# Turning row tiles and softmax weights by DMA instead of on TensorE in a four-layer graph network

**Trace summary.** The page is one execution under the profiler, slowest core; times in us unless marked ns, Lnnn a source line. Parts: engine busy times, 40 slices in busy tenths (PEclk is TensorE's granted clock), DMA queues, the critical chain, the costliest instruction groups (busy, mean ns, idle before and its releaser), DMA issues.

```text
span 2286.9 us, 42015 instructions
## 1 busy us (share of the span) xinstructions
PE 2204.5 (96%) x16753; PEld 1227.5 (54%) x16753; DVE 1662.2 (73%) x2827; ACT 1018.8 (45%) x1649; POOL 952.7 (42%) x1438
## 2 busy tenths in 40 slices
PE   7899999999999999999999999999999999999967
PEld 4355555555555555555555555555555555555534
DVE  4686777877687776777877687776777877687765
ACT  3444444444354534444444354534444444354433
POOL 4253444435354353434435354353434435354341
PEclk9899999999999999999999999999999999999988
DMA  5200001000000100000000000100001000000000
GB/s 166 97 1 19 20 7 32 1 26 14 19 20 1 38 2 19 19 7 32 2 26 13 19 19 1 38 1 19 20 6 33 1 25 14 19 20 1 19 1 19
DMA packets 26370, 49.13 MB, mean 21 GB/s; under 512 B 3520, under 2 KB 3520, under 8 KB 26176
## 3 DMA queue, kind: packets, MB, share of 16 engines
q1 hardware_dynamic: 26176, 46.45, 6.2%
HBM read 29.66 MB, written 16.78 MB: 20 GB/s over the span
## 4 chain that ended last, share of the span: by engine, by line
PE 80%; DVE 11%; ACT 4%; issue 2%; POOL 1%; DMA 0%; SPq 0%; DVEq 0%; ACTq 0%; POOLq 0%
PE bank_p L272 48%; PE bank_b L272 15%; DVE pt_lo L1091 4%; PE bank_s L440 4%; PE bank_b L330 2%; PE bank_w L448 2%; PE bank_b L374 2%; ACT pt_hi L730 2%; PE bank_w L461 2%; PE bank_b L356 1%; PE bank_w L464 1%; DVE bn L957 1%; DVE work L1112 1%; DVE x_late L1116 1%; PE bank_w L413 1%
## 5 line engine op out<-in xcount | busy, mean ns | idle before, releaser
L1349 POOL TENSOR_SCALAR var_eps<-mean_var 128x1 f32<-128x1 f32 x320 | 78.1, 244 | 809.3 <-DVE mean_var L960 806.0
L1367 POOL TENSOR_TENSOR work<-work,row_max 128x512 f32<-128x512 f32 x128 | 133.4, 1042 | 193.1 <-DVE row_max L1078 191.3
L1091 DVE SCALAR_TENSOR_TENSOR pt_lo<-bank_w,pt_hi 64x512 f16<-64x512 f32 x256 | 176.3, 689 | 41.0 <-ACT pt_hi L730 37.2
L1352 POOL TENSOR_TENSOR rstd<-var_eps,neg_half 128x1 f32<-128x1 f32 x320 | 190.3, 595 | 26.6
L272 PE MATMUL bank_p<-ht_a_hi,Q_hi 128*128 128x512 f16 x512 | 196.5, 384 | 3.3 <-DVE ht_a_lo L971 3.0
L272 PE MATMUL bank_p<-ht_a_lo,Q_hi 128*128 128x512 f16 x512 | 196.4, 384 | 0.0
L1046 DVE SCALAR_TENSOR_TENSOR q_lo<-bank_p,bias_q,q_hi 64x512 f16<-64x512 f32 x128 | 95.5, 746 | 138.6 <-ACT q_hi L702 137.7
L272 PE MATMUL bank_p<-ht_a_hi,Q_lo 128*128 128x512 f16 x512 | 196.1, 383 | 0.0
L272 PE MATMUL bank_p<-ht_a_hi,K_hi 128*128 128x512 f16 x512 | 194.2, 379 | 1.3 <-DVE q_lo L1049 0.8
L272 PE MATMUL bank_p<-V_hi,ht_a_hi 128*128 128x512 f16 x512 | 194.1, 379 | 0.0
L272 PE MATMUL bank_p<-ht_a_lo,K_hi 128*128 128x512 f16 x512 | 194.0, 379 | 0.0
(11 more groups left out here) (171 smaller groups left out, 6005.7 us busy)
## 6 DMA issues: line engine op xcount, KB each, us to landing
x_in<-in_x_dram SPq DMA_DIRECT2D x64, 256.0 KB, 2.6
out_dram<-x_late SPq DMA_DIRECT2D x64, 256.0 KB, 2.0
x_mid<-in_L_gnn_weight_dram SPq DMA_DIRECT2D x1, 1024.0 KB, 8.1
x_late<-in_L_gnn_Wq_dram SPq DMA_DIRECT2D x1, 1024.0 KB, 10.5
work<-in_L_gnn_Wk_dram SPq DMA_DIRECT2D x1, 1024.0 KB, 12.6
x_mid<-in_L_gnn_Wv_dram SPq DMA_DIRECT2D x1, 1024.0 KB, 10.0
x_late<-in_L_gnn_w_qkv_dram SPq DMA_DIRECT2D x1, 1024.0 KB, 5.1
work<-in_L_gnn_w_qkv_dram SPq DMA_DIRECT2D x1, 1024.0 KB, 7.4
```

The costliest lines, as they stand in the source:

```text
L1091: sub = dve.scalar_tensor_tensor(out=pt_lo[k, t % 2, :, k], scalar=PS, in1=pt_hi[k, t % 2, :, k], in0=bank_w[J_PT[t] % 2][k, :].rearrange( ...
L1352: pool.tensor_tensor(rstd[:, L, t:t + 1], var_eps[:, L, t:t + 1], neg_half[:, :], ALU.pow)\
L1367: pool.tensor_tensor(heads, heads, row_max[:, t, :].unsqueeze(2).broadcast_to((P, H, N)), ALU.subtract).then_inc(sub_ready[L], 1)
```

**Starting point.**

| | before |
|---|---|
| time, median of 3 runs (lowest to highest) | 2286.68 us (2284.45 to 2286.94) |
| the profiled execution: its time, its span | 2288.65 us, 2286.9 us |
| mean granted TensorE clock | 0.988 |
| busy share: TensorE, VectorE, ScalarE, GpSimd | 96%, 73%, 45%, 42% |
| chain that ended last: TensorE, VectorE, ScalarE | 80%, 11%, 4% |
| DMA bytes of the program | 49.13 MB |

**Task.**

```python
h = relu(layernorm(x)); x = x + norm_adj @ (h @ W0) + b0                       # layer 0
h = relu(layernorm(x)); q, k, v = h @ Wq.T, h @ Wk.T, h @ Wv.T                 # layer 1
rel = adj.T * (q @ k.T); x = x + (rel / norm(rel, axis=2)) @ v
h = relu(layernorm(x)); q, k, v = split(h @ w_qkv)                             # layer 2, 8 heads of 64
o = softmax(mask(q @ k.T / 8)) @ v @ w_proj + b_proj
x = x + o + (layernorm(o) * gamma + beta)
h = relu(layernorm(x)); q, k, v = h @ Wq + bq, h @ Wk + bk, h @ Wv + bv        # layer 3, 8 heads of 64
x = x + softmax(q @ k.T / 8 + mask) @ v
```

**Modification.** The normed rows of layers 1, 2 and 3 are split into halves while they are still rows (`h16`), and the softmax weights too (`prow`, with zeros off the diagonal). One transposing DMA, issued from SyncE, then turns both halves of a row tile into `ht`. The weights of layer 2 go by one such transfer of 128 rows a tile, those of layer 3 by two of 64 rows. The turns on TensorE and the reads of their banks are gone. The banks of PSUM become three rings: two of three banks (`bank_p`, `bank_b`) and one of two (`bank_z`, for scores and attended values). The four lists are put in a new order with a fourth stage, in which the first steps of the next group (n) start ahead. A cut of the diff:

```diff
+        h16 = sb("h16", [P, 2, 2, D], F16)
+        ht = [sb(f"ht{i}", [P, 2 * NC, ROWS], F16) for i in range(2)]
+        prow = sb("prow", [P, 2, 2, NJ, 2 * B2, N], F16)
+        pt = sb("pt", [P, 2, 2, 2, NJ, P], F16)
-        bank_w = [bank("bank_w0"), bank("bank_w1")]
-        bank_s = [bank("bank_s0"), bank("bank_s1")]
-        bank_p = [bank("bank_p0"), bank("bank_p1")]
-        bank_b = [bank("bank_b0"), bank("bank_b1")]
+        bank_z = [bank(f"bank_z{i}") for i in range(2)]
+        bank_p = [bank(f"bank_p{i}") for i in range(3)]
+        bank_b = [bank(f"bank_b{i}") for i in range(3)]
...
 @block.sync
+            def turn_rows(L, g, t):
+                sp.wait_ge(hl_ready[L], 4 * g + t + 1)
+                sp.dma_start_transpose(ht[g % 2][:, :, t * P:(t + 1) * P],
+                                       h16[:, t % 2, :, :].rearrange("p s d -> p (s d)")).then_inc(ht_in[L][t], 16)
+            def turn_weights(L, g, t):
+                sp.wait_ge(prow_lo, 8 * g + (4 if L == 3 else 0) + t + 1)
...
+                if L == 2:
+                    sp.dma_start_transpose(pt_pairs[t % 2].rearrange("p s j b r q -> p (s j b) (r q)"),
+                                           prow[:, t % 2, :, :, :, :].rearrange("p s j b k -> p (s j b k)"))\
+                      .then_inc(pt_in[t], 16)
+                    return
+                for r in range(2):
+                    sp.dma_start_transpose(pt[:, t % 2, r, :, :, :].rearrange("p s j (b q) -> p (s j b) q", b=B2),
+                                           prow[r * HD:(r + 1) * HD, t % 2, :, :, :, :]
+                                           .rearrange("p s j b k -> p (s j b k)")).then_inc(pt_in[t], 16)
...
 @block.tensor
-            def turn1(g, t):
...
-            def turn(L, g, t):
-                dst = w_bank(w_turned(L, g) + t, t)
-                pe.wait_ge(h_ready[L], 4 * g + t + 1)
-                for c in range(NC):
-                    mm = pe.transpose(dst[:, c * P:(c + 1) * P], h_a[:, t % 2, c * P:(c + 1) * P], ident[:, :])
-                mm.then_inc(w_done, 1)
-            def turn_weights(L, g, t):
...
             def query(L, g, c):
                 dst = p_bank(g, J_Q[L] + c)
                 if c == 0:
-                    pe.wait_ge(w_lo_s, w_turned(L, g) + NT)
+                    for t in range(NT):
+                        pe.wait_ge(ht_in[L][t], 16 * (g + 1))
...
 @block.scalar
+                    act.activation(h[:, t % 2, :], src[:, t, :], ACT.Relu, **norm)
+                    act.activation(h16[:, t % 2, 0, :], src[:, t, :], ACT.Relu, **norm).then_inc(h_ready[L], 1)
...
 @block.vector (layer 3; layers 1 and 2 on @block.gpsimd with a subtraction)
-            def turn_lo(L, g, t):
...
+            def rows_lo(L, g, t):
+                dve.wait_ge(h_ready[L], 4 * g + t + 1)
+                lo(h16[:, t % 2, 1, :], h_a[:, t % 2, :], h16[:, t % 2, 0, :], hl_ready[L])
             def weights_lo(L, g, t):
...
+                dve.tensor_tensor(prow[:, t % 2, 1, :, 0:4:3, :], weights_of(work, t), prow[:, t % 2, 0, :, 0:4:3, :],
+                                  ALU.subtract).then_inc(prow_lo, 1)
```

More of the change, by code:

```diff
@@ L183, in gnn_kernel @@
         h_ready = [sem(f"h_ready{i}") for i in range(4)]
+        hl_ready = [None] + [sem(f"hl_ready{i}") for i in range(1, 4)]
+        ht_in = {L: [sem(f"ht_in{L}_{t}") for t in range(NT)] for L in (1, 2, 3)}
         xb0_ready = sem("xb0_ready")
@@ new lines, in body @@
+            def body(gn, gb, ga, gp):
+                n, b, a, p = gn is not None, gb is not None, ga is not None, gp is not None
+                if a:
+                    turn_rows(2, ga, 1)
+                if is_group(ga, 0):
+                    load_weights(9)
+                if b:
+                    load_rows(gb, 2)
+                if is_group(gb, 0):
+                    load_bias0()
+                if a:
+                    turn_rows(2, ga, 2)
+                    turn_rows(2, ga, 3)
+                if p:
+                    turn_weights(3, gp, 0)
+                    turn_weights(3, gp, 1)
+                    turn_weights(3, gp, 2)
+                    turn_weights(3, gp, 3)
+                    store_rows(gp, 0)
+                    store_rows(gp, 2)
+                if is_group(ga, 0):
+                    load_weights(10)
+                if is_group(gb, 0):
+                    load_weights(2)
+                    load_weights(1)
+                    load_biases()
+                if p:
+                    store_rows(gp, 1)
+                    store_rows(gp, 3)
+                if is_group(gb, 0):
+                    load_weights(3)
+                if a:
+                    turn_weights(2, ga, 0)
+                    turn_weights(2, ga, 1)
+                if b:
+                    turn_rows(1, gb, 1)
+                if a:
+                    turn_weights(2, ga, 2)
+                if b:
+                    turn_rows(1, gb, 0)
+                if a:
+                    turn_weights(2, ga, 3)
+                if b:
+                    turn_rows(1, gb, 2)
+                    turn_rows(1, gb, 3)
+                if is_group(gb, 0):
+                    load_weights(4)
+                if a:
+                    turn_rows(3, ga, 0)
+                if is_group(gb, 0):
+                    load_weights(5)
+                if a:
+                    turn_rows(3, ga, 1)
+                    turn_rows(3, ga, 2)
+                if is_group(gb, 0):
+                    load_weights(6)
+                    load_weights(8)
+                if is_group(gn, 0):
+                    load_weights(0)
+                if is_group(gb, 0):
+                    load_weights(7)
+                if a:
+                    turn_rows(3, ga, 3)
+                if n:
+                    load_rows(gn, 1)
+                    load_rows(gn, 0)
+                if b:
+                    turn_rows(2, gb, 0)
+                if n:
+                    load_rows(gn, 3)
@@ L261, in _ @@
+            for i in range(-1, GROUPS + 2):
+                body(*stages(i))
             for t in range(NT):
@@ new lines, in project2, with body @@
+                pe.wait_ge(z_read, NZ * g + Z_A[2] + t + 1)
+                weights_here("P2", g, t)
+                rows_product(dst, "P2", halves(g), t).then_inc(p_done, 1)
+            def body(gn, gb, ga, gp):
+                b, a, p = gb is not None, ga is not None, gp is not None
+                if p:
+                    value(3, gp, 2)
+                    value(3, gp, 3)
+                if a:
+                    query(2, ga, 0)
+                if p:
+                    attend(3, gp, 0)
+                if a:
+                    query(2, ga, 1)
+                if p:
+                    attend(3, gp, 1)
+                if a:
+                    query(2, ga, 2)
+                if p:
+                    attend(3, gp, 2)
+                if a:
+                    query(2, ga, 3)
+                if b:
+                    adj0(gb, 0)
+                    adj0(gb, 1)
+                if p:
+                    attend(3, gp, 3)
+                if a:
+                    key(2, ga, 0)
+                    key(2, ga, 1)
+                if b:
+                    adj0(gb, 2)
+                    adj0(gb, 3)
+                if a:
+                    key(2, ga, 2)
+                    key(2, ga, 3)
@@ L500, in body @@
                     scores(2, ga, 1)
-                    value(2, ga, 0)
                 if b:
@@ L519, in body @@
-                if b:
-                    turn1(gb, 0)
-                if a:
-                    project2(ga, 0)
-                    attend(2, ga, 2)
-                if b:
-                    turn1(gb, 1)
-                if first:
+                    scores(2, ga, 2)
+                if b:
+                    proj0(gb, 2)
+                if a:
+                    value(2, ga, 0)
+                    scores(2, ga, 3)
+                    value(2, ga, 1)
+                    value(2, ga, 2)
+                    value(2, ga, 3)
+                    attend(2, ga, 0)
@@ L541, in body @@
                     multiply_m1(3)
+                    turn_v1()
                 if a:
+                    attend(2, ga, 1)
+                    project2(ga, 0)
+                    project2(ga, 1)
+                    attend(2, ga, 2)
+                    attend(2, ga, 3)
+                    project2(ga, 2)
                     project2(ga, 3)
-                if first:
-                    turn_v1()
-                    conv_m1()
                 if b:
-                    for t in range(3):
-                        query1(gb, t)
@@ L581, in body @@
-                for t in range(2):
-                    if a:
-                        key(3, ga, t)
-                    if b:
-                        out1(gb, t + 2)
-                if a:
+                    value1(gb, 2)
+                    value1(gb, 3)
+                    out1(gb, 0)
```

(196 more changed lines are left out.)

986 lines of the change are left out of this document (442 added, 544 removed).

**Estimate beforehand.** The prediction took TensorE, busy 96% of the span, as the bound: 2287 us less 141 for turns, less 20 of old idle time, plus 30 of new waits, about 2156; it predicted 2155 us, range 2095 to 2275.

**After the run.** Faster: a run takes 4.0% less time than it did.

The kernel after takes 2194.39 us (median of 4 runs, 2189.19 to 2198.03) against 2286.73 us for the kernel before, also measured in four runs. The ratio is 0.9597, with a 95% interval of 0.9573 to 0.962, so it is 4% faster.

The account below looks back on a forecast made before the run.

Parts of the forecast that it names:

- A turn is not hidden behind anything: TensorE's queue: turns follow products and score tiles with no gap, so each 0.44 us turn counts toward the end.
- At 73% busy VectorE has room: VectorE loses reads of PSUM and, at 73% busy, was taken to have room; no time was put on it.
- ScalarE had room: ScalarE gains a second activation per row tile; at 45% busy it was said to have room.
- The size of the turns: Turns taken off TensorE: 320 tiles of four at 0.44 us each, 141 us less.
- 30 us of new waits against 20 us won back: TensorE's waits: 30 us added by transfer latency, 20 us regained from 45 us of idle time ahead of the turns.
- The ends: First and last groups: named among the places where the 30 us of new transfer waits would arise.
- The strongest way to the other side: DMA queue: turning transfers seven times slower than plain ones, about 2,500 us of queue, time about 2,550 us; slower's chance 0.20.
- a sixth: Share of the span for 117 MB of added transfers on the 16 DMA engines, 358 us at the plain rate.
- The deeper rings: Three-deep rings of PSUM banks: may give back part of 45 us of idle time ahead of turns; 20 us counted.

**Why the prediction was right, and where it was not.**

**The outcome and its main cause.** The change was forecast to bring the kernel from 2287 to 2155 us; it took 2194.4 us, inside the forecast range of 2095 to 2275 and 39 us above its centre. The main cause of the 4% is that two queues got shorter together. TensorE lost the turns, 8.9 us of work in each group of 135.7 us, and VectorE's busy time fell from 100.1 to 92.6 us a group. There one operation of 128 partitions took the place of two reads of half banks at each tile of softmax weights (95.4 us in all against 176.3), and GpSimd took over the low halves of the row tiles of layers 1 and 2; against that stands a new short operation on the row sums of the softmax (37.8 us in all). In the old kernel neither queue alone was enough: with three of four turns of the normed rows left out it took 2286.9 us, no less than before; with only VectorE's lower halves of these rows cut, 14 us less; with both, 46 us less. In the new kernel both are needed too. With the turns put back on TensorE and all else as after, the kernel took 2275.3 us, 81 of the 92 us lost. With 7.4 us a group of VectorE operations put back it took 2272.65 us, 78 us lost; most of these operations stood ahead of the weights' transfers, and up to 17 of the 78 us are a lower clock, so it is not the price of VectorE's load in any place. The two losses together exceed the gain of 92 us: with either queue long again, most of the gain is gone.

**"A turn is not hidden behind anything" was wrong for the old kernel.** It was read from a chain of waits in which turns and products followed each other with no gap, and from TensorE's 96%. But three of four turns of the normed rows taken out of the old kernel won nothing (2286.9 us): TensorE's time fell by 24 us in a stretch of 1136 us and its idle time rose by the same, in waits for VectorE. Ahead of one of the long waits VectorE was busy for 7.84 of 7.98 us. A chain shows one longest path and says nothing about a second that is nearly as long.

**"At 73% busy VectorE has room" is the step whose reasoning failed.** The 73% are a mean over the span. Around layer 2's attended values VectorE was busy 30.6 of 35 us, and at the turn of a group 15.7 of 17 us. Cutting only its lower halves for the row tiles in the old kernel gave 14 us; cutting these and the turns gave 46 us. The forecast came out on the right side because the change relieved VectorE too. The prediction knew that VectorE would lose reads, but its sum did not need it, so here it was lucky. ScalarE had room, as said, and its busy time even fell from 1018.8 to 977.3 us.

**The size of the turns was right.** 320 tiles at 0.44 us were 141 us. TensorE's work fell by 8.9 us a group, 143 us in 16 groups, and by 157 us over the whole span, ends included. It has 1,280 matmuls less, which are exactly the turns.

**"30 us of new waits against 20 us won back" was mis-sized by 38 us, in the new waits.** Idle time in a group rose from 1.8 to 4.8 us, a net 48 us in 16 groups where 10 had been put (66 us over the whole span). The old waits ahead of the turns did go with the turns: 13.9 of the 15.1 us of idle time in a stretch of 1136 us, about 27 us in 16 groups, where 20 had been put. The new waits are what is left of the sum, about 75 us where 30 had been put. The ends, which the forecast feared for, cost nothing in sum: the start is 3 us later and the end 5 us shorter. The waits are for the most part at the attended values, which need the softmax weights (32 of 41 us in that stretch): with their transfers left out from the second group on the kernel took 2133.2 us, 61 us less, and the waits at the attended values went from 56.0 to 2.4 us. Row transfers, 192 of them with 3.1 us to landing, made TensorE wait three times in the whole program. The difference is the chain: a row tile has long products between it and its use, while the weights of a tile go through a buffer of two, so that 1.2 to 1.9 us of issuing and 4.4 us of landing stand between the softmax of one tile and the weights of the next but one.

**The strongest way to the other side did not come.** Turning transfers were forecast to be dangerous at seven times the plain cost. They cost twice as much: 162 GB/s of the 16 engines' time against 328 GB/s for the plain ones. They took 725 us, a third of the span and not a sixth. The whole queue's 39.5% is a mean as well: in a stretch of 17 us in which TensorE waits for the weights of layer 3, the DMA engines were 81% busy, and SyncE issued eight transfers in 15.26 us without a pause. So the waits at the weights are shown to come from the transfers, but what share of them is issuing, rate or landing was not tried.

**The deeper rings alone did not win the time, but the new order stands on them.** With rings of two and the new order the kernel took 2495.3 us, 301 us more, with waits for VectorE's reads of value and query banks. With the turns put back all the rest of the change is worth 11 us net. How the gain would divide between order, rings and VectorE's load was not tried; the old order with rings of three could not be built, since all eight banks were taken.

**One transfer of 128 rows instead of two of 64 matters.** With layer 2's weights also sent in halves, the bytes the same, the kernel took 2270.8 us, 76 us more. The Trainium skill, "DMA: Bandwidth & Descriptors", section Rules for kernel authors, says that two transfers to disjoint halves of the partitions serialize and advises one of 128 partitions. The 76 us agree with the advice; whether the two transfers serialize no run here shows, only that SyncE is held about 1.85 us for each, whole or half. One transfer a tile for layer 3 was not tried; its product takes the weights as the stationary operand and wants them in another layout.

**What to carry to other kernels.**

A queue that is 96% busy may have a twin. Before pricing work taken from the busiest engine, look at the busy time of the second one in short stretches: where it is near 90% in one of them, removing the first engine's work alone may bring nothing, and a change that relieves both is worth far more than either half. When work is moved from an engine to DMA, count the buffers between producer and transfer: row tiles with long products behind them hid 3 us to landing here, while the softmax weights with their two buffers made TensorE wait in every group. Look at the DMA engines in short stretches too: 39.5% on average was 81% there.

**What the runs showed of the hardware.**

- A turning transfer from SBUF to SBUF moved 157 to 162 GB/s by the time its packets took on the 16 engines, against 328 GB/s of the plain transfers of the kernel before. The Trainium skill, "Advanced Engine Details and Errata", section X-Bar Transpose (TRN2), has such transfers as fast as regular ones; the measurement differs, for float16 tiles of 128 x 1,024 (rows), 128 x 2,048 and 64 x 2,048 (weights). The turning transfers went in packets of 249 bytes on the mean (471,040 of them), the plain ones in packets of 1,775 bytes. The rates hold for the sum over the program and not for one transfer alone.
- Issuing one took SyncE 1.23 us (rows) and about 1.9 us (weights: a median of 1.85 us for 128 rows and 1.87 us for 64), and it landed 3.1 and 4.4 us after issue. A transfer of 64 rows, half the bytes, was not cheaper to issue.
- A few more microseconds of waiting can cost as much again in clock. With layer 2's weights in halves TensorE stood still for 0.39 and 4.35 us with 0.87 us of work between, and the granted clock was 0.64 in the mean of the 8 us from 1109 us on, so it was at the level of 1.2 GHz for most of them; in the kernel after, with waits up to 1.8 us in the steady state, it stayed at 1.00 in the mean. The 24 matmuls behind the wait took 7.13 us instead of 5.18. Of the 76 us that the halves cost, 37 are idle time of TensorE. The mean granted clock over the span (0.967 against 0.984) leaves up to 40 us for the clock, which fits the other 39.
